# Attention masks as sixteen 32x32 tiles ahead of the scores, and states turned in place in a fused graph-LSTM-attention kernel

**Trace summary.** One profiled execution on the slowest core, in us unless ns is written; L12 is line 12 of the kernel. 1 busy time (PEld: TensorE's weight loads), 2 busy tenths in 40 slices (PEclk: granted clock), 3 DMA queues, 4 the chain that ended last, 5 costly groups with the idle time before them and its releaser, 6 DMA issues.

```text
span 492.1 us, 9492 instructions
## 1 busy us (share of the span) xinstructions
PE 461.4 (94%) x3268; PEld 372.3 (76%) x3268; DVE 361.7 (73%) x777; ACT 372.0 (76%) x1000; POOL 219.7 (45%) x245
## 2 busy tenths in 40 slices
PE   5999999989999999999999999979999999999952
PEld 4998899867777899999888787857666767676641
DVE  1578877877777777777665578567898899888545
ACT  2498888886686666676756745598999999999980
POOL 0014343463353533343422132321588788867671
PEclk9999999999999999999999999999999999999985
DMA  4422111100000000000000001000012211300102
GB/s 135 123 82 70 44 43 43 43 0 1 1 2 0 0 2 0 1 0 2 0 1 0 0 23 43 1 22 23 24 44 74 60 45 45 88 23 23 44 23 64
DMA packets 30010, 15.50 MB, mean 32 GB/s; under 512 B 1008, under 2 KB 29968, under 8 KB 29968
## 3 DMA queue, kind: packets, MB, share of 16 engines
q1 hardware_dynamic: 29616, 14.81, 10.6%
q10 hardware_dynamic: 352, 0.15, 0.1%
HBM read 10.76 MB, written 4.19 MB: 30 GB/s over the span
## 4 chain that ended last, share of the span: by engine, by line
PE 80%; ACT 11%; DVE 4%; issue 3%; DMA 1%; POOL 0%; POOLq 0%; ACTq 0%; SPq 0%; DVEq 0%
PE bank L539 16%; PE bank L540 16%; PE bank L541 16%; ACT probs L956 7%; PE bank L762 4%; PE bank L748 3%; PE bank L550 3%; PE bank L572 3%; PE bank L775 3%; PE bank L704 3%; PE bank L560 3%; PE bank L723 2%; PE bank L712 2%; PE bank L682 2%; PE bank L737 2%
## 5 line engine op out<-in xcount | busy, mean ns | idle before, releaser
L922 ACT ACTIVATE gate<-bank,gate_bias 128x512 f32<-128x512 f32 (+1 forms) x182 | 113.6, 666 | 21.8 <-PE bank L541 20.7
L956 ACT ACTIVATE probs<-bank,neg_max 128x128 f32<-128x128 f32 x256 | 91.4, 384 | 7.6 <-DVE neg_max L1124 7.1
L460 POOL TENSOR_TENSOR cell<-gate,cell 128x512 f32<-128x512 f32 (+1 forms) x32 | 42.4, 1326 | 84.4 <-ACT gate L922 84.2
L539 PE MATMUL bank<-state_hi,wih_lo 128*128 128x512 f32 (+1 forms) x182 | 71.4, 392 | 0.6 <-ACT gate L922 0.6
L541 PE MATMUL bank<-state_hi,wih_hi 128*128 128x512 f32 (+1 forms) x182 | 70.9, 390 | 0.0
L540 PE MATMUL bank<-state_lo,wih_hi 128*128 128x512 f32 (+1 forms) x182 | 70.9, 390 | 0.0
L925 ACT ACTIVATE cell_tanh<-cell 128x512 f32<-128x512 f32 (+1 forms) x50 | 30.6, 613 | 49.8 <-DVE cell L1107 44.1
L956 ACT ACTIVATION_READ_ACCUMULATOR probs<-bank,neg_max 128x1 f32 x256 | 57.0, 223 | 0.0
L539 PE MATMUL bank<-hid_hi,whh_lo 128*128 128x512 f32 (+1 forms) x128 | 49.8, 389 | 0.2 <-DVE hid_lo L1118 0.2
L540 PE MATMUL bank<-hid_lo,whh_hi 128*128 128x512 f32 (+1 forms) x128 | 49.1, 383 | 0.0
L541 PE MATMUL bank<-hid_hi,whh_hi 128*128 128x512 f32 (+1 forms) x128 | 48.9, 382 | 0.0
(11 more groups left out here) (119 smaller groups left out, 1054.8 us busy)
## 6 DMA issues: line engine op xcount, KB each, us to landing
xr<-in_x SPq DMA_DIRECT2D x32, 256.0 KB, 2.9
out_dram<-res SPq DMA_DIRECT2D x16, 256.0 KB, 2.4
w_raw<-in_L_gnn_Wih SPq DMA_DIRECT2D x4, 256.0 KB, 3.7
w_raw<-in_L_gnn_Whh SPq DMA_DIRECT2D x3, 256.0 KB, 3.4
wqkv<-in_L_gnn_W SPq DMA_DIRECT2D x1, 192.0 KB, 3.3
wg<-in_L_gnn_Wg ACTq DMA_DIRECT2D x2, 64.0 KB, 2.7
bg_rows<-in_L_gnn_bg SPq DMA_DIRECT2D x2, 64.0 KB, 5.1
adj_nat<-in_adj SPq DMA_DIRECT2D x1, 64.0 KB, 2.0
```

What stands on the lines that cost most here:

```text
L460: pool.tensor_tensor(c, columns(gate[j.turn][GATE_F], j.p), c, ALU.mult).then_inc(kept_done, 1)
L539: pe.matmul(out_bank, lo, x_hi, start=first, stop=False)
L922: act.activation(columns(gate[j.turn][k], p), columns(bank[:, j.banks + k, :], p), GATE_FUNCTION[k], bias=gate_bias[:, 4 * (p - 1) + k:4 * ...
L956: e = act.activation(probs[h][:, b, :], bank[:, S_BANK[h], batch(b)], ACT.Exp, bias=neg_max[:, h, b:b + 1], accum_out=den[q][:, b * HEADS ...
```

**Timings so far.**

- time, median of 3 runs: 494.19 us (492.56 to 495.01)
- profiled execution: its own time, its span: 494.7 us, 492.1 us
- busy share PE, DVE, ACT, POOL: 94%, 73%, 76%, 45%
- chain that ended last: PE 80%, ACT 11%, DVE 4%
- mean granted TensorE clock: 0.985 of full speed

**Computes.**

```python
# x [64, 128, 128], adj [128, 128] mostly zero
def graph(x):
    h = relu(einsum('ts,bsh->bth', adj, x @ Wg0 + bg0))
    h = relu(einsum('ts,bsh->bth', adj, h @ Wg1 + bg1))
    for p in range(1, 5):                 # windows of p steps; an LSTM's last state
        last = lstm_last(Wih[p-1], Whh[p-1], bih[p-1], bhh[p-1], windows(h, p))
        h = h.at[:, arange(T // p) * p + p - 1, :].set(last)
    return h

def attention(h):                         # 4 heads of 32
    q, k, v = heads(h @ W)
    mask = where(adj == 0, -inf, 0.0)
    scores = einsum('bhid,bhjd->bhij', q, k) / sqrt(32) + mask
    return einsum('bhij,bhjd->bhid', softmax(scores), v)

x = layernorm(x + graph(x))
x = layernorm(x + attention(x))
```

**Patch.** The mask of head h is no longer one 128x128 identity against 128x512 mask values, but four tiles of 32x32: the identity's diagonal block for rows `(h + c) % 4` times those 32 rows of a mask, written to output rows of block c. As the block of rows read isn't the block of rows written, `mask` now holds four copies, copy h rotated by 32h rows. Copies 1 to 3 come from six more loads of `adj` into `state` (not yet in use then), which GpSimd compares with zero. All sixteen tiles of a group are issued together right ahead of its scores, where before the four masks stood in four places of the body. The states of all groups are turned where they lie, with a stride of 64 elements; GpSimd's gather and the buffers `hg` are gone. `b_raw` lies in `state` too, and VectorE waits for the mask and the bias sum before it first writes `state`.

```diff
-        mask = sb(ctx, "mask", [P, 1, P], BF16)
+        mask = sb(ctx, "mask", [P, HEADS, P], BF16)
-        hg = [sb(ctx, f"hg{q}", [P, GB, STEPS]) for q in range(2)]
-        b_raw = sb(gcn_mem, "b_raw", [4 * MAX_SKIP, 2, P])
+        SHIFTED = (HEADS - 1) * P // BATCH
+        adj_shifted = state[:, 0:SHIFTED, :].rearrange("k t b -> k (t b)").rearrange("k (h j) -> k h j", j=P)
+        b_raw = state[0:4 * MAX_SKIP, SHIFTED:SHIFTED + 4, :].rearrange("k t b -> k (t b)").rearrange("k (n j) -> k n j", n=2)
...
             sp.dma_start(bg1_rows[:], bg1.partition_broadcast(P)).then_inc(bg1_in, 16)
+            for h in range(1, HEADS):
+                shift = h * HEAD_DIM
+                sp.dma_start(adj_shifted[shift:P, h - 1, :], adj[0:P - shift]).then_inc(shifted_in, 16)
+                sp.dma_start(adj_shifted[0:shift, h - 1, :], adj[P - shift:P]).then_inc(shifted_in, 16)
...
+            pool.wait_ge(shifted_in, 16 * 2 * (HEADS - 1))
+            pool.tensor_scalar(mask[:, 1:HEADS, :], adj_shifted, 0.0, MASKED, ALU.is_equal, ALU.mult).then_inc(mask_made, 1)
...
-            def gather_state(g, q):
-                if not exists(g) or g < IN_PLACE:
-                    return
-                reach(pool, hgT_mm, g - 1)
-                pool.tensor_copy(hg[q][:], state[:, :, bass.ds(g * GB, GB)].rearrange("k t b -> k b t")).then_inc(hg_done, 1)
...
-            pool.wait_ge(hid_done, ALL_JOBS)
...
-                gather_state(g + 5, r)
...
             def turn_states(g, q):
-                if g < IN_PLACE:
-                    pe.wait_ge(hid_done, HALF_JOBS)
-                else:
-                    pe.wait_ge(hg_done, g - IN_PLACE + 1)
+                pe.wait_ge(hid_done, HALF_JOBS if g < GROUPS // 2 else ALL_JOBS)
...
                 for b in range(GB):
-                    h = state[:, :, g * GB + b] if g < IN_PLACE else hg[q][:, b, :]
-                    mm = pe.transpose(bank[:, HGT_BANK.get(g, TOKEN_BANK), batch(b)], h, ident[:])
+                    mm = pe.transpose(bank[:, HGT_BANK.get(g, TOKEN_BANK), batch(b)], state[:, :, g * GB + b], ident[:])
...
-            def masks(g, h):
+            def masks(g):
                 if g == 0:
-                    pe.wait_ge(gate_done, ALL_GATES - HEADS + 1 + gates_of(1).index(S_BANK[h] - 4))
-                    pe.wait_ge(mask_made, 1)
+                    pe.wait_ge(gate_done, ALL_GATES)
+                    pe.wait_ge(mask_made, 2)
                     pe.wait_ge(ident_bf_made, 1)
                 else:
-                    pe.wait_ge(exp_done, (g - 1) * HEADS + h + 1)
-                pe.matmul(bank[:, S_BANK[h], :].rearrange("i (b j) -> i b j", b=GB), ident_bf[:],
-                          mask[:].to_broadcast([P, GB, P]), start=True, stop=False)
+                    pe.wait_ge(exp_done, g * HEADS)
+                for c in range(HEADS):
+                    for h in range(HEADS):
+                        rows = head((h + c) % HEADS)
+                        pe.matmul(bank[head(c), S_BANK[h], :].rearrange("i (b j) -> i b j", b=GB), ident_bf[rows, rows],
+                                  mask[rows, h:h + 1, :].to_broadcast([HEAD_DIM, GB, P]), start=True, stop=False)
...
             def body(g, q):
                 r = (q + 1) % 2
                 turn_outputs(g - 2, q)
                 if g > 0:
                     piece_k(g + 1, r)
                 piece_v(g + 1, r)
-                masks(g + 1, 0)
                 piece_q(g + 1, r)
                 turn_probs(g, 0)
                 values(g - 1, r)
                 turn_probs(g, 1)
-                masks(g + 1, 1)
                 turn_x1(g + 2, q)
                 turn_probs(g, 2)
-                masks(g + 1, 2)
-                masks(g + 1, 3)
+                masks(g + 1)
                 scores(g + 1, r)
                 turn_states(g + 4, q)
                 turn_probs(g, 3)
```

More of the change, by code:

```diff
@@ L40 @@
 FIRST = 3
-IN_PLACE = 5
 MASKED = -1e30
@@ L249, in build @@
         half_made, var1_done, var2_done = sem("half_made"), sem("var1_done"), sem("var2_done")
-        adj_in, wg0_in, wg1_in, bg0_in, bg1_in = (sem(s) for s in ("adj_in", "wg0_in", "wg1_in", "bg0_in", "bg1_in"))
+        adj_in, shifted_in, wg0_in, wg1_in, bg0_in, bg1_in = (sem(s) for s in ("adj_in", "shifted_in", "wg0_in", "wg1_in", "bg0_in", "bg1_in"))
         w_in = [sem(f"w_in{n}") for n in range(2 * MAX_SKIP - 1)]
@@ L271, in build @@
             sem(s) for s in ("cell_done", "tanh_done", "hid_done", "hid_hi_done", "hid_split", "last_hi_done", "last_split"))
-        hg_done, hgT_mm, y_done, bn1_done, mv1_done, rstd1_done, x1_done = (
-            sem(s) for s in ("hg_done", "hgT_mm", "y_done", "bn1_done", "mv1_done", "rstd1_done", "x1_done"))
+        hgT_mm, y_done, bn1_done, mv1_done, rstd1_done, x1_done = (
+            sem(s) for s in ("hgT_mm", "y_done", "bn1_done", "mv1_done", "rstd1_done", "x1_done"))
         x1T_mm, x1T_done, q_mm, q_done, k_mm, k_done, v_mm, v_done = (
@@ L810, in _ @@
             lstm_schedule(pe, job, between)
-            for h in range(HEADS):
-                masks(0, h)
+            masks(0)
             scores(0, 0)
@@ L1066, in pass1_hidden @@
                     return
+                if isinstance(g, int) and g == 0:
+                    dve.wait_ge(mask_made, 2)
+                    dve.wait_ge(bias_sum, 1)
                 dve.wait_ge(tanh1_done, g + 1)
```

**After the run.** New time over old: 1.0052, so slower.

| | before | after |
|---|---|---|
| time, median of 20 runs each | 493.78 us | 496.46 us |
| ratio, 95% interval | | 1.0052 (1.0037 to 1.0066) |
| profiled execution: its span | 492.1 us | 495.3 us |
| busy PE, DVE, ACT, POOL in us | 461.4, 361.7, 372.0, 219.7 | 457.8, 362.2, 371.9, 209.6 |

The change makes the kernel slower by 2.7 us, less than a third of the 9 us that were forecast. The executions of each kernel fall into two groups about 2 us apart (492.2 to 493.4 and 494.2 to 495.1 before, 494.7 to 495.3 and 496.2 to 497.3 after), so medians also depend on how many fall into which; within the groups the medians differ by 2.6 and 2.0 us, and the ratio given is not the quotient of the medians.

The account below looks back on a forecast made before the run. Where the change acts, a loop through ScalarE was taken to bound the kernel, not TensorE's sum of work. Masks 7, states 2.2 and loads 0.3, about 9 us more on 494.2, gave 503 us, range 497.5 to 508.5.

Parts of the forecast that it names:

- What bounds the kernel there: Attention group, 9.67 us: a loop through ScalarE (last exponential, last mask, scores, first maximum) binds, not TensorE's sum of work.
- The masks taken out of the slack return nothing: Three of four masks ran while TensorE would wait for exponentials; taking them out of there gains no time.
- The cost of the sixteen tiles: Ahead of each group's scores: 0.4 to 0.57 us more in about 15 groups, 6 to 8.5 us.
- strongest way to the other side: Tiles cost hardly more than the old last mask, state turns hide behind ScalarE: 494.5 us; chance of the same 0.07.
- The lower bound: Mask cluster, all sixteen tiles overlapping: at the scores' pace (1.17 us for 32 instructions) 0.58 us and a tail, about 0.7.
- The upper bound: Mask cluster, four tiles side by side: about 4 x 0.22, 0.88 us.
- The states: State turns ahead of the turned outputs: 0.79 us in place against 0.59 gathered; 0.2 us in 11 groups, 2.2 us.
- The dropped gathers give nothing: The gathers that the change drops were on no path, so dropping them gains no time.
- The early loads: The six early loads may cost some tenths of a microsecond; 0.3 in the sum.

**Why the prediction was right in direction and wrong in size.**

The main cause of the 2.7 us is the turning of the states in place. With that part alone (states turned with the stride, gathers dropped) the kernel took 495.62 us against 493.59 (ratio 1.0049, interval 1.0027 to 1.007), and an attention group 0.20 us longer; with the mask part alone it took 493.18 against 493.59 (ratio 1.0007, interval 0.9988 to 1.0025), and a group 0.05 us longer. What made the forecast too high is the price of the mask tiles.

- **What bounds the kernel there: right.** The prediction said that a group is bound by a loop of last exponential, masks, scores, first maximum and ScalarE's row of work, and not by TensorE's sum. After the change TensorE was busy 0.13 us less in a group and the group was 0.25 us longer. With the four full masks moved together into the loop, and no work added, the kernel took 502.93 us (ratio 1.0199): 0.65 us a group, which is what three masks at 0.22 us come to.
- **The masks taken out of the slack return nothing: right.** Where the first of them had stood, it and the two matmuls behind it had taken 1.07 us of the chain; without it these two take 1.10 us, as they then wait for VectorE's copy of the keys.
- **The cost of the sixteen tiles: wrong, and this is the step that failed.** The prediction took 0.7 to 0.88 us from the first of the sixteen mask tiles to the scores, instead of the 0.31 of the one full mask that stood there, which gave 6 to 8.5 us in all. It took 0.37 us, 0.06 more than the one full mask. In all that is under 1 us: with the mask part alone, the attention stage of the trace was 0.7 us longer. The sixteen tiles together hold the chain for 0.44 us, and one of them takes 0.385: the other fifteen follow within 0.055 us, under 4 ns each. This is the forecast's own strongest way to the other side in its mask half. Its other half, state turns hidden behind ScalarE, did not come, and so the time ended between the two.
- **Where 0.7 to 0.88 came from.** The lower bound read the scores' 37 ns an instruction as the pace at which TensorE can issue. It is not: the mask tiles followed each other at a tenth of it. The 32 score instructions read 32 rows each and write all 128 columns, and in the trace they start in eight bursts of four: about 7 ns apart within a burst, and 0.11 us from one burst to the next (0.21 from the first to the second). So 1.17 us is eight turns on shared blocks (32 rows read by 32 columns written), and not a pace of issue. The upper bound assumed that only four tiles run side by side. That is true when the tiles share blocks: with sixteen tiles of the same size on only four blocks, the cluster took 0.98 us and the kernel 503.98 us (ratio 1.0207). That this is also the forecast's 503 is in part chance, as the forecast held 2.2 us for the states, which that kernel doesn't turn in place. The change's rotated copies of the mask put each tile on a block of its own, and that is what takes 0.98 us down to 0.37.
- **The price by a rule.** The Trainium skill, "TensorE: Matmul & The Clock Gate", Part 3, "Measured speedup vs the span model", gives a pack of tiles the duration of one matmul plus about 4 ns for each further tile. With this trace's 385 ns that would be an estimate of 445 ns, and the trace has 0.44 us. For sixteen tiles on four blocks the trace shows 1.04 us: there they take turns, four at a time, 0.22 to 0.23 us apart.
- **The states: right, with mechanism and size.** The prediction said that turning a group's states takes 0.79 us instead of 0.59, ahead of the turned outputs, which VectorE's scaling, the second maximum and the second exponential wait for; 0.2 us in 11 groups, 2.2 us. Measured: 0.78 us; a wait of 0.18 us before the scaling and 0.24 before the second exponential, 0.20 us a group, 2.0 us with this part alone.
- **The dropped gathers give nothing: right.** GpSimd's busy time fell by 10 us (219.7 to 209.6), and with the states part alone the group grew by 0.20 us, what the turn on TensorE costs.
- **The early loads: open.** The prediction gave the six loads some tenths of a microsecond. In the traces the LSTM's last cell update starts at 322.76 us after the change against 322.44 before, and at 320.87 with the mask part alone against 320.57 with the states part alone, which has no such loads: 0.3 us each time. But in the kernel before with its four full masks moved together, which has no such loads either, it starts at 321.11, so that 0.3 us is no more than traces differ by without them.

Put together: 0.20 us x 11 for the states and 0.05 or 0.06 us x 15 for the masks make about 3 us, against 2.7 measured (1.8 to 3.3 by the interval of the ratio). The forecast's own terms, 7 + 2.2 + 0.3, make 9.5 us and 503.7, which it rounded to 9 and 503; with the measured cluster they would have been 0.9 + 2.2 + 0.3, about 497.6 us.

**What to carry to other kernels.**

Before you price a cluster of small matmuls, count the different 32x32 blocks that it uses (32 rows read by 32 columns written) and how often each is used. Sixteen tiles over 512 columns took 0.37 us to the next instruction on sixteen blocks, and 0.98 us on four. The pace of another group of small matmuls misled here, because those used each block more than once. TensorE's time saved outside the loop was worth nothing here: look for what ends the wait of the engine that works without a gap, and follow both of its inputs, since the 0.2 us on the turned states came in through the second maximum and not through the scores.

**What the runs showed of the hardware that was not expected.**

Tiles on different blocks start under 4 ns apart (sixteen within 0.44 - 0.385 = 0.055 us), though each needs a weight load that the trace gives 87 or 88 ns. A weight load of 128x128 f32 with elements 64 apart took a median of 254 ns against 142 ns for the gathered form, and four of them in a row lengthened the chain by 0.19 us, not by 4 x 0.11: so part of each longer load must lie behind the work before it.

The 2 us between the two groups of executions seem to arise near the start. The profiled executions before and after (494.7 and 497.1 us) are of the upper group, that with the mask part alone (493.2 us) of the lower. Eight 128x128 matmuls with the adjacency (`adjT,h`) took 1.91 us from 13.31 us on in the kernel before and 1.91 after, and 1.06 us in each of the four other traces; the 22 matmuls from about 12.4 us on took 4.4 us before and 2.5 us with the states part alone. The trace's first record of the granted clock, at full speed, begins at 16.4 us before and 16.7 after, and at 11.1 to 12.3 us in the other four, which would fit TensorE's lower level of 1.2 GHz until then; in the two long ones TensorE had by then been busy without a gap from 12.41 and 12.65 us on. It isn't shown directly, as no trace has a record for the stretch ahead of that point. In the timed executions both groups occur before and after the change.

The clock at the very end differed too. After the change it fell to 0.50 (1.2 GHz) at 480.9 us, after TensorE had been busy 1.92 of 4.9 us, and the last four turned outputs took 1.11 us together. With the states part alone it fell at 485.6 us, after 1.45 busy of 5 us, and the last four turned outputs, at 481.5 us and full clock, took 0.66 us. What decides when the clock rises or falls was not tried. This is why periods, stretches of attention and timed ratios, and not spans of single executions, carry the conclusions here.
